# Inner node stages of a graph network: the layer normalization split over ScalarE, GpSimd and VectorE

### What does this kernel compute?

```
def _layernorm(x, g, b):
    mu = x.mean(-1, keepdims=True)
    var = ((x - mu) ** 2).mean(-1, keepdims=True)
    return (x - mu) / jnp.sqrt(var + LN_EPS) * g + b
...
for i, (W, a_s, a_d, b, g, be, heads, concat) in enumerate(layers):
    h_new = _layernorm(_gat_conv(h, src, dst, W, a_s, a_d, b, heads, concat), g, be)
    if i > 0:
        h_new = h_new + h
    h = jax.nn.relu(h_new)
```

### What does the change do?

In the inner stages the two fused operations that normalized on VectorE (`(o - mean) * g`, then `* rstd + b`) are gone. VectorE computes `shift = -mean * rstd`, a column of 128 values. ScalarE writes `o * rstd + shift` into the same slot of `O`, after the square root of the next tile in its order. GpSimd multiplies by the row g, behind the weighing of the tile two further on. VectorE adds the row b, one step later than before; in layer 2 the addition of the relu of the layer before follows, as it did. ScalarE's copy of the transposed tile and its copies behind the projection each come one step later. The first node stage keeps its computation, and its function is only renamed.

```diff
--- before.py
+++ after.py
@@ -585,6 +585,7 @@
         mv = ph.sb("mv", [P, TILE_RING, 2])
         sd = ph.sb("sd", [P, TILE_RING, 1])
         rstd = ph.sb("rstd", [P, TILE_RING, 1])
+        shift = ph.sb("shift", [P, TILE_RING, 1])
         eps = ph.sb("eps", [P, 1])
         vecs = ph.sb("vecs", [P, 2, C])
         bias3, Wx = st["bias3"], st["Wx"]
@@ -617,6 +618,10 @@
         ext_ready = ph.sem("ext_ready")
         shares_ready = ph.sem("shares_ready")
         owned = ph.sem("owned")
+        scaled = ph.sem("scaled")
+        shift_ready = ph.sem("shift_ready")
+        centred = ph.sem("centred")
+        moved = ph.sem("moved")
         h_out = [ph.sem(f"h_out{k}") for k in range(TILE_RING)]
         ext_out = [ph.sem(f"ext_out{k}") for k in range(TILE_RING)]
         block = ph.block()
@@ -708,11 +713,21 @@
                 a = by_head(acc[:, b, 0:RW])[:, :, 0:D]
                 g.tensor_tensor(a, a, es[:, 1, b, :].unsqueeze(2).broadcast_to([P, H, D]), ALU.mult).then_inc(owned, 1)
 
+            def scale(b):
+                o = O[:, b % TILE_RING, :]
+                g.wait_ge(centred, b + 1)
+                g.tensor_tensor(o, o, vecs[:, 0, :], ALU.mult).then_inc(scaled, 1)
+
             if not first:
                 g.wait_ge(shares_ready, 1)
+                g.wait_ge(vecs_in, 32)
                 for b in range(NB):
                     weigh_sum(b)
                     weigh_own(b)
+                    if b >= 2:
+                        scale(b - 2)
+                for b in (NB - 2, NB - 1):
+                    scale(b)
 
         @block.vector
         def _(v):
@@ -743,7 +758,6 @@
                 v.wait_ge(vecs_in, 32)
 
             N1 = 1 if first else 2
-            N2 = 1 if first else 2 + (layer >= 2)
 
             def gather_in(i, slot, last):
 
@@ -766,50 +780,56 @@
                 v.bn_aggr(mv[:, slot, :], stats[:, slot, :]).then_inc(stats_ready, 1)
                 assert ch.n == N1
 
-            def finish(i, slot, last):
+            def invert(i, slot):
 
                 b = TILE_RING * i + slot
-                ch = Chain(v, chain2, b * N2)
-                o = acc[:, bass.ds(b, 1), 0:C].rearrange("p a c -> p (a c)") if first else O[:, slot, :]
-                hn = Hn[:, slot, :]
                 v.wait_ge(sd_ready, b + 1)
-                ch.add(v.reciprocal(rstd[:, slot, :], sd[:, slot, :]))
-                yield
-                ch.wait()
-
+                v.reciprocal(rstd[:, slot, :], sd[:, slot, :]).then_inc(chain2, 1)
+                yield
+                v.wait_ge(chain2, b + 1)
+                if first:
+                    v.wait_ge(turned, b + 1)
+                    if not is_zero(i):
+                        v.wait_ge(h_out[slot], 16 * i)
+                    v.tensor_scalar(Hn[:, slot, :], acc[:, bass.ds(b, 1), 0:C].rearrange("p a c -> p (a c)"), mv[:, slot, 0:1],
+                                    rstd[:, slot, :], ALU.subtract, ALU.mult).then_inc(h_ready, 1)
+                else:
+                    v.tensor_scalar(shift[:, slot, :], mv[:, slot, 0:1], rstd[:, slot, :], -1.0, ALU.mult, ALU.mult
+                                    ).then_inc(shift_ready, 1)
+
+            def finish(i, slot):
+
+                b = TILE_RING * i + slot
+                o = O[:, slot, :]
+                v.wait_ge(scaled, b + 1)
+                v.wait_ge(turned, b + 1)
                 if not is_zero(i):
                     v.wait_ge(h_out[slot], 16 * i)
-                v.wait_ge(turned, b + 1)
-                if first:
-                    v.tensor_scalar(hn, o, mv[:, slot, 0:1], rstd[:, slot, :], ALU.subtract, ALU.mult).then_inc(h_ready, 1)
-                else:
-                    ch.add(v.scalar_tensor_tensor(out=o, in0=o, scalar=mv[:, slot, 0:1], in1=vecs[:, 0, :],
-                                                  op0=ALU.subtract, op1=ALU.mult))
-                    yield
-                    ch.wait()
-                    scaled = v.scalar_tensor_tensor(out=o if layer >= 2 else hn, in0=o, scalar=rstd[:, slot, :], in1=vecs[:, 1, :],
-                                                    op0=ALU.mult, op1=ALU.add)
-                    if layer == 1:
-                        scaled.then_inc(h_ready, 1)
-                    else:
-                        ch.add(scaled)
-                        yield
-                        ch.wait()
-
-                        v.scalar_tensor_tensor(out=hn, in0=prev[:, slot, :], scalar=0.0, in1=o, op0=ALU.max, op1=ALU.add
-                                               ).then_inc(h_ready, 1)
-                assert ch.n == N2
+                if layer == 1:
+                    v.tensor_tensor(Hn[:, slot, :], o, vecs[:, 1, :], ALU.add).then_inc(h_ready, 1)
+                    return
+                v.tensor_tensor(o, o, vecs[:, 1, :], ALU.add).then_inc(moved, 1)
+                yield
+                v.wait_ge(moved, b + 1)
+                v.scalar_tensor_tensor(out=Hn[:, slot, :], in0=prev[:, slot, :], scalar=0.0, in1=o, op0=ALU.max, op1=ALU.add
+                                       ).then_inc(h_ready, 1)
 
             for _ in gather_in(0, 0, False):
                 pass
 
             def step(i, slot, last):
 
-                following = iter(()) if last else gather_in(i + (slot + 1) // TILE_RING, (slot + 1) % TILE_RING, False)
-                for _ in zip_longest(following, finish(i, slot, last)):
+                turns = [] if last else [gather_in(i + (slot + 1) // TILE_RING, (slot + 1) % TILE_RING, False)]
+                turns.append(invert(i, slot))
+                if not first and (slot or not is_zero(i)):
+                    turns.append(finish(i - (slot == 0), (slot - 1) % TILE_RING))
+                for _ in zip_longest(*turns):
                     pass
 
-            over_ring(v, step)
+            over_ring(v, step, peeled=1 if first else 2)
+            if not first:
+                for _ in finish(NB // TILE_RING, 0):
+                    pass
             if first:
                 v.memset(st["KV"][:, :, :], 0.0).then_inc(mix_copied, 1)
                 r = 0
@@ -859,6 +879,20 @@
                 b = TILE_RING * i + slot
                 if not last:
                     std((slot + 1) % TILE_RING, b + 1)
+                if first:
+                    turn(i, slot)
+                    if slot or not is_zero(i):
+                        extend(i - (slot == 0), (slot - 1) % TILE_RING)
+                    return
+                a.wait_ge(shift_ready, b + 1)
+                a.activation(O[:, slot, :], O[:, slot, :], ACT.Identity, bias=shift[:, slot, :], scale=rstd[:, slot, :]).then_inc(centred, 1)
+                if slot or not is_zero(i):
+                    turn(i - (slot == 0), (slot - 1) % TILE_RING)
+                if slot > 1 or not is_zero(i):
+                    extend(i - (slot < 2), (slot - 2) % TILE_RING)
+
+            def turn(i, slot):
+                b = TILE_RING * i + slot
                 a.wait_ge(turned, b + 3)
                 a.wait_ge(projected, b + 1)
                 if first and not is_zero(i):
@@ -866,8 +900,6 @@
                     a.wait_ge(hT_out[slot], 16 * i)
                 a.activation(hT[:, slot, :, :].rearrange("p a b -> p (a b)"), psA[slot % 2][:, 0:C], ACT.Copy if first else ACT.Relu
                              ).then_inc(hT_ready, 1)
-                if slot or not is_zero(i):
-                    extend(i - (slot == 0), (slot - 1) % TILE_RING)
 
             def extend(i, slot):
                 b = TILE_RING * i + slot
@@ -883,6 +915,9 @@
                     a.activation(acc[:, bass.ds(b, 1), :].rearrange("p a c -> p (a c)"), zeros[:, :], ACT.Copy).then_inc(acc_clear, 1)
 
             over_ring(a, step, peeled=2)
+            if not first:
+                turn(NB // TILE_RING, 0)
+                extend(NB // TILE_RING - 1, TILE_RING - 1)
             extend(NB // TILE_RING, 0)
             if first:
                 a.wait_ge(small_in, 48)
```

### Where does the old version spend its time?

The page is one execution under the profiler, slowest core; times in us unless marked ns, Lnnn a source line. Parts: engine busy times, 40 slices in busy tenths (PEclk is TensorE's granted clock), DMA queues, the critical chain, the costliest instruction groups (busy, mean ns, idle before and its releaser), DMA issues. The chain is left out here.

```text
span 7525.0 us, 113117 instructions
## 1 busy us (share of the span) xinstructions
PE 5423.8 (72%) x23828; PEld 3511.7 (47%) x23829; DVE 5499.9 (73%) x16160; ACT 2138.4 (28%) x5415; POOL 5162.4 (69%) x5471
## 2 busy tenths in 40 slices
PE   5677878766675677777776666587878776763399
PEld 3344444444443445554544444355545544443398
DVE  6677777777777677777777778678877877778643
ACT  2122122211113233333321113244444421113466
POOL 1777777777774777777777773777777777772444
PEclk8778787877778777777777777788888877775599
DMA  6455455544443444444444434444444444444444
GB/s 211 138 142 146 141 146 142 145 135 140 136 135 115 118 121 123 121 124 122 122 114 112 111 110 138 116 125 127 129 126 126 128 118 112 110 111 138 144 70 64
DMA packets 531615, 949.93 MB, mean 126 GB/s; under 512 B 117850, under 2 KB 366049, under 8 KB 531030
## 3 DMA queue, kind: packets, MB, share of 16 engines
q0 software_dynamic: 259808, 691.84, 34.5%
q1 hardware_dynamic: 254610, 235.89, 10.2%
q10 hardware_dynamic: 16612, 15.96, 0.6%
HBM read 796.92 MB, written 151.73 MB: 126 GB/s over the span
## 5 line engine op out<-in xcount | busy, mean ns | idle before, releaser
L1246 POOL DMA_INDIRECT edges_G<-rows,edges_index x4980 | 4736.2, 951 | 1554.7 <-issue 1478.3
L1446 PE MATMUL edges_ps_o<-edges_G,edges_OH 128*128 128x264 f32 x9960 | 3541.0, 494 | 301.8 <-DVE edges_G L1715 173.2
L1446 PEld LDWEIGHTS edges_ps_o<-edges_G,edges_OH 128*128 128x128 f32 x9960 | 2139.0, 236 | 1130.4 <-issue 637.2
L1733 DVE TENSOR_TENSOR acc<-acc,edges_ps_o 128x264 f32 x2490 | 1049.0, 421 | 836.2 <-PE edges_ps_o L1446 561.6
L1715 DVE TENSOR_TENSOR edges_G<-edges_G,edges_ps_c 128x1024 f32<-128x1024 f32 x1245 | 1500.2, 1205 | 1.7 <-ACT edges_G L1266 1.5
L1290 ACT ACTIVATE edges_OHT<-edges_ps_far 128x512 bf16<-128x512 f32 x1245 | 742.2, 596 | 1365.1 <-PE edges_ps_far L1406 1365.0
L1414 PE MATMUL edges_ps_s<-ident,edges_alpha 128*128 128x128 f32 x249 | 112.7, 453 | 1234.6 <-DVE edges_alpha L1609 1234.6
L1707 DVE TENSOR_TENSOR edges_OH<-edges_ps_c,relT 128x512 f32<-128x512 f32 x1245 | 848.5, 682 | 0.1
L1591 DVE COPY edges_node<-terms 128x12 bf16 x2490 | 478.3, 199 | 290.2 <-issue 71.9
L1414 PEld LDWEIGHTS edges_ps_s<-ident,edges_alpha 128*128 128x128 f32 x249 | 43.5, 175 | 1343.8 <-DVE edges_alpha L1609 1343.8
L1406 PE MATMUL edges_ps_far<-edges_rels,pole_rows 5*128 5x512 bf16 x1245 | 614.6, 494 | 39.7 <-DMA WT<-in_L_mix_b 18.2
(11 more groups left out here) (377 smaller groups left out, 6209.8 us busy)
## 6 DMA issues: line engine op xcount, KB each, us to landing
edges_G<-rows,edges_index POOLq DMA_INDIRECT x4980
xslot<-edges_blank SPq DMA_DIRECT2D x80, 650.0 KB
edges_masks<-lanes_of SPq DMA_DIRECT2D x123, 192.0 KB
rows<-node_ext SPq DMA_DIRECT2D x147, 130.0 KB, 2.2
experts_X<-xslot SPq DMA_DIRECT2D x105, 130.0 KB, 2.0
node_rows<-rows SPq DMA_DIRECT2D x98, 130.0 KB
h<-node_Hn SPq DMA_DIRECT2D x98, 128.0 KB, 1.7
W<-in_L_ffn_W SPq DMA_DIRECT2D x16, 512.0 KB
```

Of the source, the lines that this page charges most:

```text
L1246: g.indirect_dma_start(G[n][:, s, 0:RW], None, dr["rows"], bass.IndirectOffsetOnAxis(index[n][:, s:s + 1], 0)).then_inc(gathered[n], 16)
L1446: mm = pe.matmul(ps_o[BANK_OF[g]][:, 0:GW], OH[:, 2 * g + j, :], G[n][:, 2 * g + j, :], start=(j == 0), stop=(j == 1))
L1733: v.tensor_tensor(a, a, ps_o[BANK_OF[g]][:, 0:GW], ALU.add).then_inc(added, 1)
```

### How fast was the old version?

| | |
|---|---|
| median of 3 runs | 7537.68 us (7537.13 to 7540.5) |
| the profiled execution's own time | 7526.77 us |
| its span | 7525.0 us |
| granted TensorE clock, mean | 0.777 |
| first inner node stage (layer 1) | about 2306 to 2425 us |
| VectorE busy from 2306 to 2420 us | 98.72 of 114 us |
| GpSimd busy from 2306 to 2420 us | 64.01 of 114 us |
| ScalarE busy from 2306 to 2420 us | 62.51 of 114 us |
| second inner node stage (layer 2) | ends at about 4706 us |
| VectorE busy from 4575 to 4706 us | 107.94 of 131 us |
| GpSimd busy from 4575 to 4706 us | 55.38 of 131 us |
| ScalarE busy from 4575 to 4706 us | 63.74 of 131 us |

### What did the forecast say?

It took VectorE to hold the first inner stage before, and rings of steps across engines to hold both stages after: 3 us (first stage) + 10 (second) + 5 (drain) = 18 us slower, 7555 us, range 7524 to 7588.

### Faster or slower?

The kernel now needs 1.0% more time.

The changed kernel took 7613.5 us (median of 5, 7612.9 to 7616.21) against 7537.68 us before (median of 5, 7537.05 to 7540.5): 1.0101 times the time, 95% interval 1.009 to 1.0112. It is slower by 75.8 us.

What follows compares the result with a forecast made beforehand.

Steps and rivals of the forecast that it cites:

- VectorE's relief: Both inner node stages: 0.56 us a tile less on VectorE; counted in full, 55 us less, 7483 us; chance of faster 0.13.
- the size of the round: First inner stage: dependent steps through ScalarE, GpSimd and VectorE take 2.45 us a tile, against about 2.38 before.
- some 0.07 us a tile, 3 us in all: First inner stage: the loss expected because the tile crosses engines in a ring of 2.45 us.
- Root and centring together: ScalarE's square root of tile b+1 and centring of tile b, put at 0.3 + 0.3 us.
- the second stage: Second inner node stage: 0.15 to 0.25 us a tile more than before, some 10 us.
- Its one-tile round: Second inner stage: the first stage's 2.45 us plus the last operation's 0.44 us, making 2.9 us.
- a ring over the loads: Second inner stage: Hn, load of the tile four on, GpSimd, VectorE; near 6 us for two tiles, 3.0 a tile.
- the drain: End of both inner stages: one more step in each, about 5 us together.

### Why was the prediction wrong in size?

**The main cause.** The measured loss is a round of dependent steps that passes through ScalarE, GpSimd and VectorE within the time of one tile: square root of tile b+1, centring of b, scale of b, shift addition of b, and behind that addition, in VectorE's order, the statistics of b+2, which the next root needs. It takes 3.14 us in the first inner stage, where a tile took 2.37 us before in the steady part, and makes that stage 161.3 us long instead of 124.6; in the second a tile went from 2.87 to 3.62 us. With the same operations and only the centring moved ahead of the root the two stages gave back 21.9 of the 75.1 us; with the scale row moved back to VectorE they gave back 40.5; with half of the projection left out the first stage took 161.5 us and kept its 3.14 us a round.

**Right: VectorE's relief does not count.** The prediction saw that VectorE would give up 1.21 us a tile and take back less, that none of VectorE, ScalarE and GpSimd would be full, and that the round just named would hold the first stage. VectorE's busy share there fell from 86% to 61%, and the stage became longer.

**Wrong: the size of the round.** It was put at 2.45 us and measured 3.14, so "some 0.07 us a tile, 3 us in all" for the first stage became 36.7 us. This is the step that failed: the order of the steps was right, and the durations put into the sum were not. Three terms were too small. Root and centring together were put at 0.6 us; from the root's start to the end of the centring it took 0.79, since the centring lasts 0.585 us and not the 0.384 us of ScalarE's copy of the transposed tile out of PSUM, which has the same shape. The shift addition was put at 0.49 us, the mean of VectorE's other addition; it took 0.82, because GpSimd, having just released it with the scale, goes straight on to weigh and reads SBUF beside it; with GpSimd idle it took 0.42. The trace of before already had this: there the first fused operation took 0.87 us at 2339.43, beside a weighing begun at 2339.41, and 0.47 us at 2421.45, when GpSimd had nothing left to do, and the mean of 0.65 hides the two. And the 0.15 us between statistics and aggregate, where the column product sits, was put at nothing without a reason. These are 0.19, 0.33 and 0.15 us; with 0.06 more for the scale they make 0.73, and 0.04 fell the other way in the small terms: the 0.69 us missed. The round had been put right at the 2.38 us a tile of before, so each 0.1 us beyond it costs 49 times 0.1, some 5 us a stage.

The Trainium skill, in ScalarE: Activation LUTs, section "What ACT_TABLE_LOAD costs", gives an activation 186 ns plus 0.833 ns an element, and about 93 ns more for each column operand. By that, an estimate for 256 elements with a bias and a scale column is 186 + 213 + 186 = 585 ns. The trace agrees with 585.

**Wrong: the second stage.** It was put 0.15 to 0.25 us a tile longer, 10 us in all, and came out some 0.75 us a tile and 38.4 us longer. Its one-tile round was put at 2.9 us, the round of the first stage and 0.44 us for the last operation; in undisturbed tiles it took 3.35. The root with its centring, the shift addition and the scale are too small in it as before, while the last operation adds only 0.21 us, since it fills the gap ahead of the aggregate. The prediction held a ring over the loads, at 3.0 us a tile, for the longer one; GpSimd's wait on loads fell instead, from 66.1 to 31.9 us. What it left out was TensorE: the granted clock went from 0.75 to 0.50, and in every other tile the copies behind the projection end after the statistics. The root is then some 0.35 us late, the last operation runs beside GpSimd's weighing (up to 0.79 us for 0.41), and the round takes near 3.9 us. With half of the projection left out both were gone and this stage was 12.9 us shorter, which bounds that part from above; 25.5 us of its loss stay without it.

**Wrong, small: the drain.** One step more at the end of each stage was put at 5 us together. A stage less 48 times its period is 14.0 us before and 13.9 after in the first, and 15.1 and 18.2 in the second: 3 us.

**TensorE's clock was not the cause in the first stage.** It fell from 0.93 to 0.50, and it is tempting to name it as the cause. It stayed at 0.50 when half of the projection was left out, and so did the time. In the kernels with shorter periods, which give TensorE the same work, it was higher: 0.66 at 2.93 us from weighing to weighing (shift addition behind the statistics), 0.71 at 2.86 (centring ahead of the root), 0.78 at 2.61 (scale row on VectorE). In the second stage the projection's lateness at the lower clock cost at most 12.9 us.

**What stays open.** How much of the 0.40 us by which the shift addition is stretched would be won by itself was not tried alone; moving the scale back to VectorE took the stretch off the shift addition together with the hop, and VectorE's first addition, ahead of the statistics, rose from 445 to 630 ns beside the weighings instead. So the stretch is a part of the round that caused the loss, and its share in the 75.1 us is known only from the sum of one round, 0.40 of 3.14 us. No order tried here brought the stages back to 124.6 and 147.7 us: the last operation of a tile one step later leaves the load of the tile four on one step less of time, and with the scale back on VectorE that ring was what the trace showed, at 2.61 us a tile.

### What carries over to other kernels?

Work taken off the fullest engine was worth nothing here, because a round of dependent steps through three engines was longer than that engine's work. Before such a change, write down the round that the fixed orders of the engines make with the duration of each step in its own form and with what will run beside it, and count over how many tiles it is spread. Look at the spread of a duration, too, and not only at its mean: a row operation that takes 0.47 us or 0.87 by what runs beside it has no use for 0.65. An operation that releases another engine and then goes on reading SBUF itself may stretch the very instruction that it released. When a last step moves one tile later, look at what its end starts (here a load into a ring of four slots): the slots left are part of the change.

### What did the runs show of the hardware?

- An activation of 128x256 elements in SBUF with column bias and column scale took 585 ns, a copy of the same size out of PSUM without columns 384 ns before and 361 in the changed kernel.
- A VectorE addition with two SBUF inputs took 0.42 us alone and 0.82 us beside GpSimd's row operations, while the statistics, with one input, kept 0.41 us beside the same work.
- TensorE's granted clock stood at 0.50 through whole stages in which it was busy for 125.38 of 142 us at that clock, with a pause of 0.30 to 0.55 us ahead of the transpose in the tiles read; before, at 0.93, it had been busy for 74.54 of 105 us.
